# Value products moved from the projection into attention's opening, their bias carried through Wo, and attention's maxima joined by groups of four tiles

## The edit

The value products leave `project`: the turned rows of all 8 chunks stay on chip (in the space that attention's exponentials and band take later), and 16 units of two row tiles each are multiplied by Wv between the first maxima of LEAD, and copied out by ScalarE. The bias of the values is no longer added to them: it is multiplied by Wo at the start of `combine` and added with the bias of the output. The zeros at the edges of the band rows are stored in `project` instead of at the start of `attend`. The first band loads come after the value products and the first guard. The maxima of a pair are joined in four groups of four tiles, each between two key maxima, and the order of the banks changes for tiles 5, 6, 13, 14 and 15 of keys.

```diff
-                for w, name in ((wq, "Wq"), (wk, "Wk"), (wv, "Wv")):
+                for w, name in ((wq, "Wq"), (wk, "Wk")):
                     sp.dma_start(w[:], io[f"L0_attn_{name}"].rearrange("(c p) n -> p c n", p=P)).then_inc(weights_in, 16)
                 with nc.allow_non_contiguous_dma(reason="a bias to a column, once"):
                     for b_, name in ((bq, "bq"), (bk, "bk")):
                         sp.dma_start(b_[:], io[f"L0_attn_{name}"].rearrange("(c p) -> p c", p=P)).then_inc(weights_in, 16)
-                sp.dma_start(bv[:], io["L0_attn_bv"].rearrange("(a n) -> a n", a=1).to_broadcast([P, E])).then_inc(weights_in, 16)
+
+                sp.dma_start(wv[:], io["L0_attn_Wv"].rearrange("(c p) n -> p c n", p=P)).then_inc(wv_in, 16)
...
+                    if c in (2, 4):
+
+                        pool.wait_ge(zeros_done, 1)
+                        for c0 in (0, BW - P):
+                            pool.dma_start(hbm["band"][c // 2 - 1].rearrange("(t p) w -> p t w", p=P)[:, :, c0:c0 + P],
+                                           zeros[:].rearrange("p (t w) -> p t w", w=P)).then_inc(zeros_stored, 16)
...
-                    act.activation(xt[:, c % 2], pt[:], ACT.Copy).then_inc(xt_done, 1)
+                    act.activation(xt[:, c], pt[:], ACT.Copy).then_inc(xt_done, 1)
...
-                    sem_wait(pe, vb_done, 4 * c)
-                    for t in range(4):
-                        for e in range(2):
-                            mm = pe.matmul(pv[:, t], xt[:, k, e, t * P:(t + 1) * P], wv[:, e], start=e == 0, stop=e == 1)
-                    mm.then_inc(v_done, 1)
...
-                    dve.wait_ge(v_done, c + 1)
-                    for t in range(4):
-                        at = 4 * c + t
-                        dve.tensor_tensor(v_all[:, at // ST, :, at % ST, 0:D], pv[:, t].rearrange("p (h d) -> p h d", d=D),
-                                          bv[:].rearrange("p (h d) -> p h d", d=D), ALU.add).then_inc(vb_done, 1)
...
-        pb = sb("a_p", [P, 2, S])
-        band = sb("a_band", [P, ST, RW])
+
+        pb = wide[:, 0:2 * S].rearrange("p (k s) -> p k s", k=2)
+        band = wide[:, 2 * S:2 * S + ST * RW].rearrange("p (t w) -> p t w", t=ST)
...
-        GUARD_OPS, SPLIT_OPS, TREE_OPS = 4, 4, 10
-
-
-        banks = lambda j: (1, 2, 0, 3) if j == 7 else (2, 1, 3, 0) if j == 8 else (0, 1, 2, 3) if j < 7 else (2, 3, 0, 1)
+        GUARD_OPS, SPLIT_OPS, TREE_OPS = 10, 4, 10
+
+
+        ORDERS = {5: (1, 0, 2, 3), 6: (1, 0, 2, 3), 7: (1, 2, 0, 3), 8: (2, 1, 3, 0), 13: (3, 2, 0, 1), 14: (3, 2, 0, 1), 15: (3, 2, 0, 1)}
+        banks = lambda j: ORDERS[j] if j in ORDERS else (0, 1, 2, 3) if j < 8 else (2, 3, 0, 1)
...
+        GROUP = 7
...
+        VU = NT // 2
+        unit_at = {1 + 5 * u // 4: u for u in range(VU)}
...
+                def load_values(n):
+                    h, b, k = n // B, n % B, n % 2
+                    if n < B:
+                        sp.wait_ge(v_out, VU // B * (n + 1))
                     sp.dma_start(v[:, k], v_all[:, b, h]).then_inc(stacks_in[k], 16)
...
-                    sem_wait(sp, zeros_stored, 64)
+                    if n == 0:
+
+                        sp.wait_ge(v_made, VU)
...
                 for s in range(4):
                     band_store(0, s)
-                    band_load(0, s)
                 sp.wait_ge(to_take, 4 * ST)
                 load_m(2)
+                load_values(0)
                 band_store(1, 0)
                 guards(0)
+                for s in range(4):
+                    band_load(0, s)
                 band_store(1, 1)
                 band_store(1, 2)
...
-                pool.memset(zeros[:], 0.0).then_inc(zeros_done, 1)
-                pool.wait_ge(zeros_done, 1)
-                for a in range(2):
-                    for c0 in (0, BW - P):
-                        pool.dma_start(hbm["band"][a].rearrange("(t p) w -> p t w", p=P)[:, :, c0:c0 + P],
-                                       zeros[:].rearrange("p (t w) -> p t w", w=P)).then_inc(zeros_stored, 16)
...
+                def values(u, y):
+
+                    at = 2 * u + y
+                    if y == 0:
+                        sem_wait(pe, v_out, u - 2)
+                    for e in range(2):
+                        mm = pe.matmul(sc[u % 3][:, y * E:(y + 1) * E], xt[:, at // 4, e, at % 4 * P:(at % 4 + 1) * P], wv[:, e],
+                                       start=e == 0, stop=e == 1, skip_group_check=True)
+                    if y == 1:
+                        mm.then_inc(v_made, 1)
+
+                pe.wait_ge(wv_in, 16)
                 for T in range(LEAD):
                     relative(T, T % 2)
                     keys(T, 0)
                     keys(T, 1)
+                    if T in unit_at:
+                        values(unit_at[T], 0)
                     if turn_at(T) is not None:
                         turn_guard(T)
                     keys(T, 2)
                     keys(T, 3)
+                    if T in unit_at:
+                        values(unit_at[T], 1)
+                pe.wait_ge(v_out, VU)
...
+                def values_out(u):
+                    act.wait_ge(v_made, u + 1)
+                    b, t = 2 * u // ST, 2 * u % ST
+                    act.activation(v_all[:, b, :, t:t + 2, 0:D].rearrange("p h s d -> p s h d"),
+                                   sc[u % 3][:].rearrange("p (s h d) -> p s h d", s=2, h=H), ACT.Copy).then_inc(v_out, 1)
+
                 for T in range(LEAD):
                     relative_out(T)
+                    if T in unit_at:
+                        values_out(unit_at[T])
...
+                def join_maxima(y):
+                    g, s = y // 4, y % 4
+                    k, at = g % 2, slice(4 * s, 4 * s + 4)
+                    dve.wait_ge(taken, 4 * (4 * y + 4))
+                    dve.tensor_reduce(top_keys[:, at], top[:, k, at], AX.X, ALU.max).then_inc(guard_done, 1)
+                    dve.wait_ge(tree, TREE_OPS * (y + 1))
+                    if y == 0:
+                        dve.wait_ge(const_done, 4)
+                    dve.tensor_reduce(top_rel[:, at], acc[:, k, at], AX.X, ALU.max).then_inc(guard_done, 1)
+
                 def make_guard(g):
-                    k, done = g % 2, GUARD_OPS * g
-                    dve.wait_ge(taken, 4 * ST * (g + 1))
-                    dve.tensor_reduce(top_keys[:], top[:, k], AX.X, ALU.max).then_inc(guard_done, 1)
-                    dve.wait_ge(tree, 4 * TREE_OPS * (g + 1))
-                    dve.wait_ge(const_done, 4)
-                    dve.tensor_reduce(top_rel[:], acc[:, k], AX.X, ALU.max).then_inc(guard_done, 1)
-                    dve.wait_ge(guard_done, done + 2)
+                    dve.wait_ge(guard_done, GUARD_OPS * g + 8)
                     sem_wait(dve, guard_turned, g)
...
+                    if T % 4 == GROUP % 4 and T >= GROUP and (T - GROUP) // 4 < TILES // 4:
+                        join_maxima((T - GROUP) // 4)
+                    if T < TILES:
                         keys(T, 2)
...
-                        mm = pool.tensor_tensor(x[:, i % XR, b], x[:, i % XR, b], bo[:], ALU.add)
+                        mm = pool.tensor_tensor(x[:, i % XR, b], x[:, i % XR, b], bias_row[:], ALU.add)
                     mm.then_inc(xb_done, 1)
                 make_ident(pool, ident, ident_done)
-                pool.wait_ge(first_in, 16 * len(first))
+                pool.wait_ge(bias_done, 1)
...
+                pe.transpose(pb1[:, 0:NE * IC], b1r[:], ident[0:NE * IC, 0:NE * IC])
+                pe.transpose(pb1[:, NE * IC:NE * IC + 2], bv[:], ident[0:2, 0:2]).then_inc(b1_turned, 1)
+                pe.wait_ge(bvs_done, 1)
+                for m in range(2):
+                    mm = pe.matmul(pb1[:, NE * IC + 2:], bvs[:, m], wo[:, m], start=m == 0, stop=m == 1, skip_group_check=True)
+                mm.then_inc(bias_made, 1)
...
+                dve.wait_ge(b1_turned, 1)
+                dve.tensor_copy(b1[:], pb1[:, 0:NE * IC]).then_inc(b1_done, 1)
+                dve.tensor_copy(bvs[:], pb1[:, NE * IC:NE * IC + 2].unsqueeze(2).to_broadcast([P, 2, P])).then_inc(bvs_done, 1)
+                dve.wait_ge(bias_made, 1)
+                dve.tensor_tensor(bias_row[:], pb1[:, NE * IC + 2:], bo[:], ALU.add).then_inc(bias_done, 1)
...
+            wide = attention.enter_context(nc.sbuf_tensor("wide", [P, 2 * S + ST * RW], fp32))
+            wv = attention.enter_context(nc.sbuf_tensor("wv", [P, 2, E], fp32))
+            xt = wide[:, 0:2 * N].rearrange("p (c e t) -> p c e t", e=2, t=EC)
+            wv_in, zeros_stored = sem("wv_in"), sem("zeros_stored")
+            project(nc, io, hbm, v_all, xt, wv, wv_in, zeros_stored)
+            attend(nc, hbm, v_all, wide, xt, wv, wv_in, lambda sp: load_first(sp, io, first, first_in, x, x_in))
```

(63 more changed lines are left out.)

## The program it belongs to

```python
Q = (q @ Wq + bq).reshape(b, s, h, d).transpose(0, 2, 1, 3)
K = (q @ Wk + bk).reshape(b, s, h, d).transpose(0, 2, 1, 3)
V = (q @ Wv + bv).reshape(b, s, h, d).transpose(0, 2, 1, 3)
scores = jnp.einsum('bhid,bhjd->bhij', Q, K) / jnp.sqrt(jnp.asarray(d, q.dtype))
rel_idx = jnp.clip(pos[None, :] - pos[:, None] + MAX_REL, 0, 2 * MAX_REL)
scores = scores + jnp.einsum('bhid,ijd->bhij', Q, rel_table[rel_idx])
ctx = jnp.einsum('bhij,bhjd->bhid', jax.nn.softmax(scores, axis=-1), V)
attn = ctx.transpose(0, 2, 1, 3).reshape(b, s, e) @ Wo + bo
...
x = x + attn(layernorm(x))
x = x + moe(layernorm(x))        # top-1 of 8 experts, gelu, gated by the best two
```

## The kernel as it stood

| what | before |
|---|---|
| time, median of 3 runs (range) | 2053.68 us (2051.5 to 2054.04) |
| the profiled execution: its own time, its span | 2055.31 us, 2053.6 us |
| busy share of PE, DVE, ACT, POOL | 93%, 78%, 72%, 63% |
| maxima a_top on DVE (L771) | 2048 of 682 ns |
| exponentials a_p on ACT (L756) | 2048 of 604 ns |
| the two loads of a quarter of a band (a_band) | 512 KB in 4.5 us and 256 KB in 5.4 us, medians from issue to landing |

### Its profile

How to read it: one execution, slowest core, us unless ns; L and a number is a source line. 1 busy time by engine, 2 the same in 40 slices (tenths; PEclk the granted TensorE clock), 3 DMA queues, 4 the chain that set the end, 5 groups by cost and what they waited for, 6 DMA issues and landing times. The chain is left out here.

```text
span 2053.6 us, 42658 instructions
## 1 busy us (share of the span) xinstructions
PE 1912.8 (93%) x14231; PEld 832.1 (41%) x14231; DVE 1609.6 (78%) x2929; ACT 1482.1 (72%) x3088; POOL 1294.8 (63%) x1639
## 2 busy tenths in 40 slices
PE   5878999999999999999999999999999867599998
PEld 3531233333333333333333333333333256488887
DVE  3459899999999999999999999999995058564544
ACT  2211799999899999899999989999998722344342
POOL 3247777777777777777777777777775045543331
PEclk9975899999999999999999999999999967699999
DMA  5466566777666767666777766676765265531110
GB/s 111 145 182 186 145 193 186 190 199 207 185 186 186 199 188 207 191 183 185 194 194 197 200 183 185 199 187 194 197 195 146 73 190 180 176 123 40 39 39 15
DMA packets 315812, 338.70 MB, mean 165 GB/s; under 512 B 34302, under 2 KB 288719, under 8 KB 315472
## 3 DMA queue, kind: packets, MB, share of 16 engines
q1 hardware_dynamic: 303776, 312.24, 55.0%
q0 software_dynamic: 4688, 12.71, 2.0%
q10 hardware_dynamic: 7136, 11.02, 1.8%
HBM read 191.19 MB, written 137.22 MB: 160 GB/s over the span
## 5 line engine op out<-in xcount | busy, mean ns | idle before, releaser
L771 DVE TENSOR_REDUCE a_top<-a_m 128x1 f32<-128x512 f32 x2048 | 1273.0, 682 | 109.2 <-PE a_m L632 98.2
L756 ACT ACTIVATE a_p<-a_sc 128x512 f32<-128x512 f32 x2048 | 1109.1, 604 | 136.9 <-PE a_sc L653 55.7
L632 PE MATMUL a_m<-a_mk,a_mq 48*128 48x512 f16 x2048 | 725.4, 394 | 19.5 <-DVE a_top L771 17.6
L671 PE MATMUL a_o<-a_p,a_v 128*32 128x512 f32 x4096 | 546.4, 605 | 0.7 <-ACT a_p L756 0.7
L653 PE MATMUL a_sc<-a_ql,a_kk 51*128 51x512 f16 (+3 forms) x1280 | 414.8, 350 | 0.8 <-ACT a_p L756 0.5
L560 POOL TENSOR_SCALAR a_over<-a_diff 128x512 f32<-128x512 f32 (+2 forms) x384 | 365.8, 953 | 33.6
L653 PE MATMUL a_sc<-a_qr,a_kk 51*128 51x512 f16 (+3 forms) x1152 | 337.3, 346 | 0.2
L742 ACT ACTIVATE a_stage<-a_r 128x384 f32<-128x384 f32 x512 | 250.9, 490 | 74.4 <-PE a_r L625 66.3
L661 PE MATMUL a_sc<-a_ident,a_band 128*128 128x128 f32 x1472 | 274.1, 293 | 0.0
L632 PEld LDWEIGHTS a_m<-a_mk,a_mq 48*128 48x128 f16 x2048 | 191.4, 94 | 145.5 <-DVE a_top L771 88.8
L653 PEld LDWEIGHTS a_sc<-a_ql,a_kk 51*128 51x128 f16 x1280 | 116.7, 93 | 297.1 <-ACT a_p L756 233.7
(11 more groups left out here) (175 smaller groups left out, 2061.5 us busy)
## 6 DMA issues: line engine op xcount, KB each, us to landing
band_rows<-a_stage SPq DMA_DIRECT2D x128, 764.0 KB, 4.6
a_band<-band_rows SPq DMA_DIRECT2D x128, 512.0 KB, 4.5
a_band<-band_rows SPq DMA_DIRECT2D x128, 256.0 KB, 5.4
a_mq<-q_stack SPq DMA_DIRECT2D x64, 192.0 KB, 5.3
a_kk<-k_stack SPq DMA_DIRECT2D x64, 192.0 KB, 3.8
raw<-in_L_ffn_w ACTq DMA_DIRECT2D x10, 1024.0 KB, 6.6
a_v<-v_all SPq DMA_DIRECT2D x32, 256.0 KB, 4.5
a_mk<-k_stack SPq DMA_DIRECT2D x64, 96.0 KB, 5.3
```

The costliest lines, as they stand in the source:

```text
L632: pe.matmul(ring[(4 * T + x) % 3][:], mq[at, k, t * P:(t + 1) * P], mk[at, k, c0:c0 + 4 * P], start=True, stop=True).then_inc(to_take, 1)
L671: mm = pe.matmul(o[VC * g:VC * g + VC, :], v[:, k, j], pb[:, s % 2, 4 * P * g:4 * P * (g + 1)], start=j == 0, stop=True, skip_group_check= ...
L756: act.activation(pb[:, s % 2, 4 * P * bank:4 * P * (bank + 1)], sc[u % 3][:], ACT.Exp, scale=SOFT).then_inc(exps, 1)
L771: dve.tensor_reduce(top[:, k, t, quarter_:quarter_ + 1], ring[(4 * T + x) % 3][:], AX.X, ALU.max).then_inc(taken, 1)
```

## On the chip

Slower: a run takes 0.93% more time than it did.

The change made the kernel slower: 2068.77 us median of 5 runs (2066.80 to 2078.42), against 2053.68 us before (5 runs, 2050.44 to 2055.93). The ratio is 1.0093, with a 95% interval of 1.0072 to 1.0115. The profiled execution took 2078.42 us by its own time, a span of 2076.7 us; it is the slowest of the five, so its stages add up to some 10 us more than those of a middle one.

The account below looks back on a forecast made before the run. The prediction took VectorE to pace the opening of attention, and the maxima to hold back TensorE in the steady part. Its terms, -12 -4 +7 +5 -8 -2 +1, sum to -13, so 2040 us, range 2020 to 2057.

Parts of the forecast that it names:

- The value products in the opening (+7): Opening of attention: the extra work lifts the clock to 1.00; 32 us of products fit idle TensorE except 7 us: +7.
- strongest way to the other side: Clock stays 0.50 while values are made, their 32 us double, with a band-load stall: 2066 us; slower given 0.15.
- The projection (-12): Projection: removing value products gives back 2 us a chunk, 16 in eight; zero stores take about 4: -12.
- The hole in the opening (-4): Opening of attention: without the zero stores' traffic, the 4.3 us hole in VectorE's work goes: -4.
- The band loads ahead of a store (+5): First band loads, 3 MB, go just ahead of a band store that the copies of relative scores wait for: +5.
- The joins (-8): Steady part: four short joins replace one 710 ns reduction a head; TensorE idles 14.9 us for the maxima: -8.
- The bank orders (-2): Steady part: near bank first moves waits on ScalarE, which idles 131.3 us: -2 counted.
- The bias chain at the start of the last stages (+1): Opening of the last stage: the bias chain adds 1 us.

## Afterwards

### Why the prediction was wrong

The forecast was 2040 us, faster; the kernel takes 2068.8 and is 0.9% slower. **The main cause is that the value products, put between the first maxima of attention, made TensorE the pace of that stage at half its clock.** The opening (from the first maxima to the first scores) took 107.4 us instead of 71.3; with the products alone put back into the projection it took 67.5, and the kernel 2049.6 us, 0.4% under the kernel before on the same chip. The second error was the projection, which was to give 12 us and lost 8. Point by point, the sum being -12 -4 +7 +5 -8 -2 +1:

- **The value products in the opening (+7): the step that failed.** It counted on the extra work lifting the granted clock to 1.00, as in the projection, so that the products fit into TensorE's idle time. The clock was lifted for some stretches only: between 192 and 235 us the clock was 0.50 although TensorE is recorded busy 42.37 of 43 us. A tile with its products took 5.94 us there, against 3.18 at 1.00 and some 2.5 before. The whole item is 107.4 - 67.5 = 39.9 us in place of 7. Even at 1.00 throughout it would have been some 12 us: 16 tiles of 3.18 us in place of 2.41 (67.5 us by 28), an estimate. The forecast had the low clock as its strongest way to the other side, at 2066 us, and gave it too small a chance (0.15 for slower in all). That its 2066 lies so near the 2068.8 is in part luck: in the profiled executions the projection came out 20 us worse than forecast and the 31 pairs 15 us better. The Trainium skill, page "TensorE: Matmul & The Clock Gate", section "What's actually happening", says that the throttle is the default and that activity releases it. With all value products in one unbroken row the trace agrees (0.50 from 143 to 148 us, 0.98 from 148 to 174); the 43 us recorded as busy here, at 0.50, do not.
- **The projection (-12): wrong sign.** Two terms failed. Taking the value products out was to give 2 us a chunk, 16 in all; with the zero stores put back the first maxima came at 138.7 us instead of 141.9, so it gave 3.2. The loop over chunks is a ring: a load of rows, the norm that waits for it, the split of queries and keys, their stores, and behind those the next load. The ring set the pace already with the value products beside it: a load is issued every 13.9 us on average in both kernels. Before, between the third load and the last:

```profile
35.92 0.46 SPq L144 DMA_DIRECT2D p_x<-in_L_attn_q  x1
...
105.18 0.45 SPq L144 DMA_DIRECT2D p_x<-in_L_attn_q  x1
```

  The same loads without the value products, the zero stores at the start of attention:

```profile
34.60 0.45 SPq L141 DMA_DIRECT2D p_x<-in_L_attn_q  x1
...
104.18 0.46 SPq L141 DMA_DIRECT2D p_x<-in_L_attn_q  x1
```

  So VectorE no longer waits 28.1 us for those products, but it waits 50.4 us for input rows where it waited 19.9. And the zero stores, taken as 4 us, cost 11.2 (149.9 less 138.7) or more, since they stand just ahead of such a load: in the five kernels that have them in the projection, each of the two rounds that begin behind them takes 19.3 to 26.3 us in place of 13.9, 12 to 20 us more in all. In the timeline of the changed kernel the load issued at 34.05 us has its norm begin 4.0 us later; the one issued at 61.52, 0.9 us behind two zero stores, 9.5 us later:

```profile
34.05 0.46 SPq L142 DMA_DIRECT2D p_x<-in_L_attn_q  x1
...
38.07 1.41 DVE L275 BATCH_NORM_STATS2 p_stats<-p_x 128x6 f32<-128x256 f32 x4 [9.59 <-DMA p_x<-in_L_attn_q]
...
60.58 2.39 POOL L195 DMA_DIRECT2D band_rows<-p_zeros  x2
...
61.52 0.45 SPq L142 DMA_DIRECT2D p_x<-in_L_attn_q  x1
71.02 1.40 DVE L275 BATCH_NORM_STATS2 p_stats<-p_x 128x6 f32<-128x256 f32 x4 [13.48 <-DMA p_x<-in_L_attn_q]
```

- **The hole in the opening (-4): right.** With the values back in the projection and the zero stores still there, the opening took 67.5 us for 71.3, 3.8 less. That run also has the band loads behind the guards, but the hole of the kernel before ended when its first band store had landed, 18.0 us after its issue behind the four zero stores, and no band load had been issued ahead of that store:

```profile
135.11 4.67 POOL L553 DMA_DIRECT2D band_rows<-a_zeros  x4 [0.30 <-POOL a_zeros L549]
...
148.59 0.40 SPq L442 DMA_DIRECT2D band_rows<-a_stage  x1
...
166.52 0.93 SPq L453 DMA_DIRECT2D a_band<-band_rows  x2
166.57 0.49 ACT L742 ACTIVATE a_stage<-a_r 128x384 f32<-128x384 f32 x1 [8.16 <-DMA band_rows<-a_stage]
```

- **The band loads ahead of a store (+5): right.** ScalarE waited 10.1 us for the band store behind these loads, and the stage in which that wait falls (first scores to first sums) grew by 6.1 us; with the store issued ahead of three of the four loads the stage fell to 51.7 us, where it had been 51.9 before the change.
- **The joins (-8): mechanism right, size too small by a factor of three.** Added alone to the kernel before, the grouped joins take 26.6 us from the 31 pairs (1372.8 to 1346.2) and make it 2028.7 us, 1.3% faster. The term was sized by TensorE's recorded idle time, 14.9 us. But VectorE's work was held up at one place of each pair by joining, and three tiles went by without any idle time of VectorE until it had caught up; TensorE's recorded idle time was little more than half of what the joins gave back. The timeline of VectorE before, where the joining stands between the maxima:

```profile
507.72 2.64 DVE L771 TENSOR_REDUCE a_top<-a_m 128x1 f32<-128x512 f32 x4
510.27 0.21 DVE L776 TENSOR_REDUCE a_top_keys<-a_top 128x16 f32<-128x64 f32 x1
510.40 0.71 DVE L779 TENSOR_REDUCE a_top_rel<-a_acc 128x16 f32<-128x544 f32 x1
511.14 0.18 DVE L784 SCALAR_TENSOR_TENSOR a_terms<-a_top_keys,a_top_rel 128x16 f32<-128x16 f32 x1
511.24 0.68 DVE L771 TENSOR_REDUCE a_top<-a_m 128x1 f32<-128x512 f32 x1
511.84 0.43 DVE L789 TENSOR_TENSOR a_terms<-a_acc,a_terms 128x16 f32<-128x16 f32 x1
512.19 3.67 DVE L771 TENSOR_REDUCE a_top<-a_m 128x1 f32<-128x512 f32 x6
```

  None of these lines has an idle time before it, while other tiles show 0.23 us of it each. The Trainium skill, page "Perfetto Trace Analysis", section "Identifying the Most-Contended Engine", says that the busy share of matmuls is no good measure of how close one is to the roofline, the limit of TensorE, because pipelined instructions look smaller in the trace. This case agrees as far as it goes: 14.9 us of recorded idle time stood beside 26.6 us of gain; no run shows that pipelining is the reason.
- **The bank orders (-2): nothing.** With the grouped joins in place the 31 pairs took 1346.2 us without the new orders and 1348.0 with them. ScalarE's idle time fell (107.3 to 87.5 us), as forecast, but no time came of it.
- **The bias chain at the start of the last stages (+1): not resolved.** The time after the last sums was 2.3 us shorter, but it lies between 410.2 and 420.7 us in the kernels of this study, those with the same code there among them.

### What to carry to other kernels

Idle time of TensorE at the low clock isn't room at the high clock: work that is put between another engine's short waits should be priced at the clock that the stage has, here 5.94 us a tile and not 3.18. When a product leaves a loop, ask first which wait ends last there without it; here the ring of load, norm and stores set the loop's pace before and after, and of 28.1 us of waiting only 3.2 came back. And a change of several parts is worth taking apart: one of its parts alone was worth 1.3%, and the others together cost more than that.

### What the runs showed of the hardware that was not expected

A TensorE that is recorded busy did not always have the high clock: in the kernel with half of each value product it stayed at 0.50 from 160 to 240 us with 76.87 of 80 us recorded busy, while in the one with all value products in one row it was 0.98 from 148 to 174 us with 26.00 of 26. So half of the work at 0.50 (4.23 us a tile) took longer than all of it at 1.00 (3.18 us). In the changed kernel the clock rose after 171 us behind products without a recorded pause, and fell between 190 and 192 us, behind a tile without value products, in which TensorE waited for VectorE (1.35 of 2 us busy from 188 to 190). What tells such stretches apart was not settled.

The time of such kernels is also less certain: two with the values between the maxima spread over 16 and 25 us (2050.61 to 2066.93 us with the zero stores put back to the start of attention, 2057.74 to 2082.85 with the band store issued ahead of three loads, ten runs each), the one with the values in the projection over 6 us (2046.42 to 2052.64, ten runs). Over the ten runs of each of the first two, time and mean granted clock of a run have a correlation of -0.88 and -0.90.
